# A decoder of two layers on eight cores: keys and values of the first cross attention placed behind the time mix, its weights loaded first, another bank for a query

## The chip, the cores and the metric

The kernel runs on the 8 cores of one Trainium2 chip. Each core takes one of the 8 batch rows and computes all of it; the cores don't talk to each other. The time is the device time in microseconds of the slowest core.

## What is computed

One row has 100 tokens of 512 channels (`x`) and a context of 722 tokens of 384 channels (`ctx_768`). Six stages follow one another, each with a norm before it and a residual sum after it, all in fp32:

```python
x = x + _L0_attn_ref(_layernorm(x), ...)            # RWKV time mix and channel mix
x = x + _L0_xattn_ref(_layernorm(x), ctx_768, ...)  # cross attention, 16 heads of 32
x = x + _L0_ffn_ref(_layernorm(x), ...)             # 8 experts, 2 chosen
x = x + _L1_attn_ref(_layernorm(x), ...)            # retention
x = x + _L1_xattn_ref(_layernorm(x), ctx_768, ...)  # cross attention, 16 heads of 64
x = x + _L1_ffn_ref(_layernorm(x), ...)             # 6 quantised layers
```

The change lies in the first two stages and the fifth. In the first, with h the normed input and hp the same one token earlier:

```python
k = (h * mix_k + hp * (1 - mix_k)) @ w_tk
v = (h * mix_v + hp * (1 - mix_v)) @ w_tv
r = sigmoid((h * mix_r + hp * (1 - mix_r)) @ w_tr)
x = x + r * _wkv(time_decay, time_first, k, v)       # a scan over the 100 tokens
x = x + sigmoid(cr @ w_cr) * (square(relu(ck @ w_ck)) @ w_cv)
```

In the second, `k = key_value @ Wk + bk` and `v = key_value @ Wv + bv` need only the context, so they can be computed at any time before the attention's scores.

## The kernel before

Every engine has a program written out by hand, and semaphores order them. What an engine is given runs in the order of its program, so a piece of work that waits holds all that is behind it.

**Loads.** SP issues nearly all transfers, on one queue. Weights come as blocks of 512 columns (1 MB, a `kv` block 0.79 MB) into a ring of seven places. `stream` (line 62) lists the blocks in the order of loading, `places` (line 81) says which earlier block each follows in its place, and `load_block` waits for that block's release before it issues. The first seven need no release. SP's program (from line 1655) issues x, the identity, the first half of the context, Wk, the parameters, w_tk, w_tv, w_tr, the second half of the context, Wv, and the first two MLP blocks.

**Keys and values.** `KeysValues` (line 756 on) cuts the keys of the first attention into eight groups (four channel chunks by two halves of the context), each three fp32 matmuls of 128 x 362 or 128 x 360 into one PSUM bank, and the values into six groups of three matmuls of 128 x 512 (the last of 82 rows). The trace has two records for an fp32 matmul, so a group is six records. Groups 0 to 7 are keys, 8 to 13 values. They use banks 6, 5 and 7 in turn; a group waits until ACT has copied the group three before it. The class also serves the second attention, with 28 groups in banks 6, 7, 4, 5.

**PE's order in the first part** (`TimeMix.tensor` at line 289 and PE's program from line 1684): seven warm-up matmuls on the identity (`keep_warm`), group 0, the four transposes of the normed input (L238) into bank 3, group 1, the products with w_tk and w_tv (L251, 32 records each), groups 2 and 3, the product with w_tr, groups 4 to 7, the transposes back (`tensor_back`, L308), group 8, the channel mix's transposes, group 9, its MLP (L260 in fp32 for the first products, L492 in split pairs after), groups 10 and 11, then the first attention: its transposes, the query's product into bank 7, and the scores, with group 12 ahead of the second scores and group 13 ahead of the third.

**The others.** DVE turns the transposed input into `tm_h` (L349), mixes it (L270, L274), copies k (L357) and runs the scans to L411; PE's transposes back wait for that. In the channel mix it does the norm (L214 to L220, with one step on POOL, L226), `tm_h` again (L729) and the mix. ACT copies the groups out (L840 for keys, L847 for values), between its steps of the scans (L317 to L333), in the order that `beside_scans` sets; ahead of its first function and at changes it loads a table.

**Second attention.** `CrossAttention.tensor` (line 1165) transposes the normed input into bank 3, calls `fill(0)` (here the low-rank factors of the last stage and value groups 24 and 25), waits for ACT's copy of the turned input, and multiplies it with two query blocks into the banks `q_banks`. Before each it waits until the last group that used the bank has been copied:

```python
        self.q_banks = (7,) if biases else (7, 6)
...
            pe.wait_ge(self.sem("kv"), self.core.kv.last_use(self.q_banks[i]))
```

Group 24 is in bank 6, group 25 in bank 7. Bank 3 holds no group; the attention's output projection goes there at its end.

## Time and profile before

| | us |
|---|---|
| median of 3 runs (489.8 to 492.01) | 491.77 |
| the profiled execution's own time | 486.92 |
| its span on core 1, the slowest | 485.1 |
| spans of the other cores | 481.6 to 484.9 |
| PE busy | 458.2 (94%) |
| DVE busy | 328.2 (68%) |
| ACT busy | 281.2 (58%) |
| mean rate of the transfers | 229 GB/s |

The profile is of one execution, on the slowest core. Its times count from the start of the span. PE's busy time holds the waits inside a stream of matmuls whose ends are modelled, so its share is no measure of how near PE is to its peak. A line number is that of the helper which issues the instruction.

### The profile page before, as it was taken

What the parts mean: (1) busy time and instruction counts of PE and PEld (TensorE: products, weight loads), DVE (VectorE), ACT (ScalarE), POOL (GpSimd) and SP (SyncE); (2) the same over time, 40 slices, a digit from 0 to 9 for tenths busy, and PEclk for the clock granted to TensorE, in tenths of its full rate; (3) what the DMA queues carried; (4) which work ended last, traced back from release to release, by engine and by line L of the source; (5) the groups of instructions that cost most, each with busy time, mean ns of one, the idle gap of its engine ahead of it and who ended that gap; (6) DMA issues with size and microseconds to landing.
All of it is one profiled execution on the core that took longest, in us unless ns stands there. A gap on an engine that the chain in (4) does not pass through costs nothing.

```text
span 485.1 us, 6876 instructions; the slowest of 8 cores (481.6 to 485.1 us)
## 1 busy us (share of the span) xinstructions
PE 458.2 (94%) x2667; PEld 320.7 (66%) x2667; DVE 328.2 (68%) x424; ACT 281.2 (58%) x368; POOL 172.8 (36%) x71
## 2 busy tenths in 40 slices
PE   2899999999999999999999999998999999999996
PEld 2684475566777777777777777768898786664332
DVE  3478784599469898999899989883022125645754
ACT  0271772678379888988898889843143216631111
POOL 1000000820004465656575757500004123840880
PEclk9999999999999999999999999999999999999999
DMA  7995497070099999999999999999375206626220
GB/s 191 333 324 210 140 303 251 1 259 4 3 328 332 328 325 342 348 351 335 353 327 331 334 351 346 344 336 250 66 251 183 86 1 200 230 75 196 84 89 18
DMA packets 19532, 111.08 MB, mean 229 GB/s; under 512 B 2312, under 2 KB 3336, under 8 KB 7724
## 3 DMA queue, kind: packets, MB, share of 16 engines
q1 hardware_dynamic: 19500, 110.63, 68.7%
q8 instruction: 22, 0.36, 0.3%
q14 instruction: 10, 0.08, 0.1%
HBM read 110.42 MB, written 0.20 MB: 228 GB/s over the span
## 4 chain that ended last, share of the span: by engine, by line
PE 75%; DVE 8%; DMA 7%; ACT 4%; issue 3%; POOL 3%; SPq 0%; POOLq 0%; DVEq 0%; ACTq 0%
PE ps L492 35%; PE ps L825 7%; DMA ring<-in_kv 5%; PE ps L251 5%; PE ps L822 4%; PE ps L936 4%; PE ps L963 4%; PE ps L950 3%; PE ps L260 3%; PE ps L238 3%; PE ps L1183 2%; DMA ring<-in_qw 2%; PE ps L1562 2%; POOL ring L1490 1%; POOL ring L1493 1%
## 5 line engine op out<-in xcount | busy, mean ns | idle before, releaser
L477 DVE TENSOR_TENSOR pairs<-ring,pairs 128x2048 fp32r<-128x2048 f32 x67 | 160.5, 2403 | 17.9 <-ACT pairs L469 16.9
L469 ACT ACTIVATE pairs<-ring 128x2048 fp32r<-128x2048 f32 x70 | 133.6, 1913 | 7.3 <-PE ps L492 7.0
L632 POOL TENSOR_TENSOR hp<-hg,hp 128x400 fp32r<-128x400 f32 x29 | 82.6, 2848 | 79.0 <-ACT hp L566 79.0
L492 PE MATMUL ps<-pairs,hp 128*100 128x512 f32 x432 | 107.4, 398 | 0.6 <-DVE hp L574 0.5
L492 PE MATMUL ps<-pairs,xp 128*100 128x512 f32 x396 | 97.2, 394 | 0.0
L492 PEld LDWEIGHTS ps<-pairs,hp 128*100 128x100 f32 x432 | 68.3, 165 | 26.0 <-DVE hp L574 1.9
L492 PEld LDWEIGHTS ps<-pairs,xp 128*100 128x100 f32 x396 | 64.9, 164 | 26.4 <-issue 0.5
L226 POOL TENSOR_TENSOR rstd<-mv,power 100x1 f32<-100x1 f32 x11 | 6.1, 554 | 187.9 <-DVE mv L218 187.9
L1077 DVE TENSOR_SCALAR_CACHE_REDUCE pr<-ps 100x724 f32<-100x724 f32 (+1 forms) x32 | 27.9, 909 | 13.7 <-PE ps L936 13.7
L1490 POOL TENSOR_SCALAR ring<-ring 128x2048 f32<-128x2048 int32 x5 | 26.9, 5370 | 18.4 <-DMA ring<-in_qw 18.1
L541 ACT ACTIVATE hs<-ps 100x512 f32<-100x512 f32 x36 | 21.5, 598 | 13.6 <-PE ps L492 13.4
L1493 POOL TENSOR_TENSOR ring<-ring 128x2048 f32<-128x2048 f32 x5 | 22.8, 4556 | 12.2 <-DMA ring<-in_scales 11.8
L936 PE MATMUL ps<-kt,qh 64*100 64x361 f32 (+2 forms) x128 | 23.4, 483 | 2.0 <-DVE pr L1077 1.3
L1562 PE MATMUL ps<-ring,xt 128*100 128x512 f32 x48 | 22.1, 602 | 3.4 <-ACT xt L1580 1.6
L1033 ACT ACTIVATE pr<-pr,nmax 100x722 f32<-100x722 f32 x16 | 14.3, 894 | 18.6 <-DVE pr L1077 18.6
L847 ACT ACTIVATE vv<-ps 128x512 f32<-128x512 f32 (+1 forms) x18 | 10.6, 592 | 24.5 <-PE ps L825 24.5
L1020 ACT ACTIVATE pt<-ps 128x500 f32<-128x500 f32 (+1 forms) x40 | 17.6, 482 | 7.8 <-PE ps L950 7.8
L963 PEld LDWEIGHTS ps<-pt,vv 128*32 128x32 f32 (+1 forms) x384 | 16.7, 123 | 7.9 <-ACT pt L1020 7.2
L251 PE MATMUL ps<-xt,ring 128*128 128x100 f32 x160 | 18.5, 276 | 3.5 <-ACT xt L1396 1.8
L822 PE MATMUL ps<-ctx_t,ring 128*128 128x362 f32 (+1 forms) x48 | 17.2, 512 | 4.8 <-DMA ring<-in_kv 4.8
L963 PE MATMUL ps<-pt,vv 128*32 128x100 f32 (+1 forms) x384 | 19.7, 251 | 1.5 <-ACT pt L1020 1.4
L251 PEld LDWEIGHTS ps<-xt,ring 128*128 128x128 f32 x160 | 18.1, 192 | 4.3 <-issue 2.2
(202 smaller groups left out, 669.2 us busy)
## 6 DMA issues: line engine op xcount, KB each, us to landing
ring<-in_w SPq DMA_DIRECT2D x85, 1024.0 KB, 11.3
ring<-in_qw SPq DMA_DIRECT2D x6, 1024.0 KB, 8.8
ring<-in_scales SPq DMA_DIRECT2D x24, 256.0 KB
ring<-in_kv SPq DMA_DIRECT2D x6, 768.0 KB, 13.5
lb<-in_lora_b SPq DMA_DIRECT2D x4, 384.0 KB, 14.9
ctx_t<-in_ctx SPq DMA_DIRECT2D x1, 543.0 KB, 7.7
ctx_t<-in_ctx SPq DMA_DIRECT2D x1, 540.0 KB, 17.4
bo_row<-in_bo SPq DMA_DIRECT2D x2, 200.0 KB
```

The lines of the kernel that those rows point to most:

```text
L251: last = pe.matmul(m.ps[:, bank, c * S:(c + 1) * S], m.slot(b)[:, k, c * P:(c + 1) * P], src[:, k, :], start=k == 0, stop=k == KC - 1)
L469: ins = act.activation(self.pair(i)[:, 0, part], m.slot(self.raw[i])[:, part], ACT.Copy)
L477: eng.tensor_tensor(self.pair(i)[:, 1], m.slot(self.raw[i]), self.pair(i)[:, 0].bitcast(F32), ALU.subtract).then_inc(self.split(i)[0], 1)
L492: last = pe.matmul(self.m.ps[0:S, bank, :], src[:, a, k, :], w[:, b, k, :], start=start and k == 0 and a == b, stop=stop and k == KC - 1 a ...
L632: pool.tensor_tensor(self.hp[:, t % 2, 1], self.hg[:, t % 2], self.hp[:, t % 2, 0].bitcast(F32), ALU.subtract).then_inc(self.sem("h_low"), 1)
L822: last = pe.matmul(m.ps[:, bank, 0:part.stop - part.start], w[pw][:, k, c * P:(c + 1) * P], ctx[pc][:, k, part], start=first, stop=final)
L825: last = pe.matmul(m.ps[0:self.rows(j), bank, :], ctx[pc][:, k, j * P:j * P + self.rows(j)], w[pw][:, k, :], start=first, stop=final)
L936: last = pe.matmul(self.scores(j)[:, n, 0:part.stop - part.start], self.qh[rows, p, :], self.kv.kt[rows, c, part], start=True, stop=True)
L963: last = pe.matmul(m.ps[r:r + D, self.value_bank(p), c * S:(c + 1) * S], self.kv.vv[:, k, self.head(p, j), :], self.pt[:, j * KVC + k, :], ...
L1077: dve.tensor_scalar(to, self.scores(j), least, None, op, ALU.min, accum_out=self.nmax(p, j)).then_inc(self.sem("scores"), 1)
L1490: own(pool.tensor_scalar(q, q.bitcast(I32), 7.5, None, ALU.subtract))
L1562: last = pe.matmul(self.bank(i), m.xt[:, k, :], m.slot(self.q[i])[:, k, :], start=False, stop=k == KC - 1)
```

## The change

It has four parts.

1. The time mix's three blocks come first in `stream`. SP issues x, the identity, the parameters, w_tk, w_tv, then the context's first half and Wk, then w_tr and the rest as before.
2. PE's order in the first part is now: eight warm-up matmuls, the transposes of the normed input, twelve warm-up matmuls, the products with w_tk and w_tv, groups 0 and 1, the product with w_tr, groups 2 to 5, two thirds of group 6, the transposes back, the last third of group 6, group 7, the channel mix's transposes, groups 8 and 9, its MLP, groups 10 and 11. `KeysValues.tensor` takes a range of the three matmuls of a group (`chunks`); it waits for the bank ahead of the first and signals after the last. ACT copies groups 0 and 1 where it copied 2 and 3, and 2 to 7 where it copied 4 to 7.
3. In the first attention, group 12 goes by thirds: one behind the transposes, one ahead of the first scores (a new call, for this attention alone), one ahead of the second scores. Group 13 stays ahead of the third.
4. The second attention's first query goes to bank 3 in place of 7. What it does behind its transposes is now a function of its own, with the same content.

```diff
 def stream():
-    blocks = [("kv", "Wk")] + [("w", n) for n in ("w_tk", "w_tv", "w_tr")] + [("kv", "Wv")]
+    blocks = [("w", n) for n in ("w_tk", "w_tv", "w_tr")] + [("kv", "Wk"), ("kv", "Wv")]
...
 class TimeMix:
...
         pe.wait_ge(m.sem("const_load"), 16)
-        keep_warm(m, pe, 7, 7)
-        beside(0)
+        keep_warm(m, pe, 7, 8)
         pe.wait_ge(m.sem("tm_norm"), 1)
         to_channels(m, pe, m.xn, 3).then_inc(m.sem("tm_turn"), 1)
-        beside(1)
+        keep_warm(m, pe, 7, 12)
         for i, b in enumerate(self.blocks):
             if i == 2:
-                beside(2)
+                beside()
...
 class KeysValues:
...
-    def tensor(self, pe, lo, hi):
+    def tensor(self, pe, lo, hi, chunks=(0, KX)):
...
-            if g >= n:
+            if g >= n and chunks[0] == 0:
                 pe.wait_ge(m.sem(f"{self.name}_kv"), g - n + 1)
...
-            for k in range(KX):
+            for k in range(*chunks):
...
-            last.then_inc(m.sem(f"{self.name}_kv_mm"), 1)
+            if chunks[1] == KX:
+                last.then_inc(m.sem(f"{self.name}_kv_mm"), 1)
...
 class Attention:
...
+        if self.clip:
+            fill(0)
         for i in range(N + lag - 1):
             if 1 <= i <= lag:
                 fill(i)
...
 class CrossAttention:
...
-        self.q_banks = (7,) if biases else (7, 6)
+        self.q_banks = (7,) if biases else (3, 6)
...
         to_channels(m, pe, m.xn, 3).then_inc(self.sem("x_turn"), 1)
-        fill(0)
+        beside_turn()
...
                 sp.dma_start(m.ident[:, :], d["ident"]).then_inc(m.sem("const_load"), 16)
-                sp.dma_start(m.ctx_t[:, :, KPARTS[0]], d["ctx"][:, :, KPARTS[0]]).then_inc(m.sem("ctx_load0"), 16)
-                m.load_block(sp, AT["kv", "Wk"])
                 sp.dma_start(m.par[:, :], d["params"]).then_inc(m.sem("param_load"), 16)
                 m.load_block(sp, AT["w", "w_tk"])
                 m.load_block(sp, AT["w", "w_tv"])
+                sp.dma_start(m.ctx_t[:, :, KPARTS[0]], d["ctx"][:, :, KPARTS[0]]).then_inc(m.sem("ctx_load0"), 16)
+                m.load_block(sp, AT["kv", "Wk"])
                 m.load_block(sp, AT["w", "w_tr"])
...
-                tm.tensor(pe, lambda i: kv0.tensor(pe, *((0, 1), (1, 2), (2, 4))[i]))
-                kv0.tensor(pe, 4, 8)
+                tm.tensor(pe, lambda: kv0.tensor(pe, 0, 2))
+                kv0.tensor(pe, 2, 6)
+                kv0.tensor(pe, 6, 7, (0, 2))
                 tm.tensor_back(pe)
-                kv0.tensor(pe, 8, 9)
-                cmix.tensor(pe, lambda pe: kv0.tensor(pe, 9, 10))
+                kv0.tensor(pe, 6, 7, (2, KX))
+                kv0.tensor(pe, 7, 8)
+                cmix.tensor(pe, lambda pe: kv0.tensor(pe, 8, 10))
                 kv0.tensor(pe, 10, N0 - 2)
-                x0.tensor(pe, lambda i: kv0.tensor(pe, *((N0 - 2, N0 - 2), (N0 - 2, N0 - 1), (N0 - 1, N0))[i]))
+
+                def values(i):
+
+                    if i < 3:
+                        kv0.tensor(pe, N0 - 2, N0 - 1, (i, i + 1))
+                    else:
+                        kv0.tensor(pe, N0 - 1, N0)
+
+                x0.tensor(pe, lambda i: values(i + 1), lambda: values(0))
...
-                    if i == 0:
-                        act.wait_ge(m.sem("param_load"), 16)
+                    if i == 2:
                         kv0.scalar(act, 0, 2)
-                    if i == 2:
-                        kv0.scalar(act, 2, 4)
                     if i == 4:
-                        kv0.scalar(act, 4, 8)
+                        kv0.scalar(act, 2, 8)
```

## Rows read from the trace of the kernel before

**Rows 1.** The page's chain that ended last: shares of the span by engine.

```profile
...
PE 75%; DVE 8%; DMA 7%; ACT 4%; issue 3%; POOL 3%; SPq 0%; POOLq 0%; DVEq 0%; ACTq 0%
...
```

**Rows 2.** PE in order of time, core 1 (start us, us, instruction, count, [idle before]).

```profile
...
4.21 3.35 PE L232 MATMUL ps<-ident 128*128 128x128 f32 x14 [4.21 <-DMA ident<-in_ident]
12.37 3.90 PE L822 MATMUL ps<-ctx_t,ring 128*128 128x362 f32 x6 [4.81 <-DMA ring<-in_kv]
...
16.46 2.02 PE L822 MATMUL ps<-ctx_t,ring 128*128 128x362 f32 x6
19.71 7.39 PE L251 MATMUL ps<-tm_a,ring 128*128 128x100 f32 x64 [1.24 <-DVE tm_a L274]
...
34.16 7.45 PE L822 MATMUL ps<-ctx_t,ring 128*128 128x360 f32 x24
41.93 0.64 PE L308 MATMUL ps<-ident,tm_a 128*100 128x128 f32 x4 [0.32 <-DVE tm_a L411]
...
45.70 0.56 PE L238 MATMUL ps<-ident,xn 100*128 100x100 f32 x4 [0.55 <-DVE xn L220]
...
49.27 1.10 PE L260 MATMUL ps<-ring,tm_a 128*100 128x512 f32 x2 [0.41 <-DVE tm_a L274]
```

**Rows 3.** PE in order of time, core 6, the first 20 us.

```profile
...
9.92 3.96 PE L822 MATMUL ps<-ctx_t,ring 128*128 128x362 f32 x6 [2.79 <-DMA ring<-in_kv]
...
14.34 2.69 PE L822 MATMUL ps<-ctx_t,ring 128*128 128x362 f32 x6
17.64 2.59 PE L251 MATMUL ps<-tm_a,ring 128*128 128x100 f32 x21 [0.60 <-DVE tm_a L274]
```

**Rows 4.** Span and granted clock of two cores.

```profile
...
core 1: 485.1 us, clock 0.999
...
core 6: 481.6 us, clock 0.998
...
```

**Rows 5.** Core 1 by stretches: length, busy by engine, PEclk, DMA share, GB/s.

```profile
...
0.00:8.00 8.00, 3.35 (x14) 3.06 (x14) 3.20 (x13) 0.00 (x0) 1.23 (x7) 1.00 0.59 143
8.00:12.00 4.00, 0.00 (x0) 0.00 (x0) 0.55 (x1) 0.00 (x0) 0.16 (x1) 1.00 1.00 286
12.00:20.00 8.00, 6.39 (x18) 3.69 (x19) 3.19 (x11) 2.41 (x3) 0.00 (x0) 1.00 0.99 337
...
```

**Rows 6.** Core 1, DVE and ACT in order of time, 0 to 50 us.

```profile
...
8.19 0.55 DVE L220 TENSOR_SCALAR xn<-u,mv,rstd 100x512 f32<-100x512 f32 x1 [0.67 <-POOL rstd L226]
...
16.36 1.28 ACT L840 ACT_TABLE_LOAD   x1 [16.36 <-PE ps L822]
...
16.74 1.25 DVE L349 TENSOR_SCALAR tm_h<-ps,par 128x100 f32<-128x100 f32 x4 [8.00 <-PE ps L238]
...
27.10 0.87 ACT L320 ACTIVATE wkv_t<-wkv_t 128x800 f32<-128x800 f32 x1 [1.75 <-DVEq L368]
...
```

**Rows 7.** Core 1, the stretch of the channel mix, columns as in rows 5.

```profile
...
49.27:78.18 28.91, 28.82 (x113) 17.32 (x114) 20.67 (x17) 18.92 (x22) 0.00 (x0) 1.00 0.75 249
...
```

**Rows 8.** Transfer issued 2.32 us into the span: count, KB, us to landing.

```profile
...
ring<-in_kv SPq DMA_DIRECT2D x1, 768.0 KB, 9.9
```

**Rows 9.** PE in order of time, core 1, 77 to 98 us.

```profile
...
78.01 5.31 PE L825 MATMUL ps<-ring,ctx_t 128*128 128x512 f32 x12
...
84.45 3.79 PE L251 MATMUL ps<-xt,ring 128*128 128x100 f32 x32 [0.78 <-ACT xt L1193]
88.91 1.46 PE L936 MATMUL ps<-kt,qh 64*100 64x362 f32 x8 [0.67 <-DVE qh L1216]
...
93.07 1.46 PE L936 MATMUL ps<-kt,qh 64*100 64x362 f32 x8
...
```

**Rows 10.** DVE in order of time, core 1, 88 to 98 us.

```profile
...
91.52 0.92 DVE L1077 TENSOR_SCALAR_CACHE_REDUCE pr<-ps 100x724 f32<-100x724 f32 x1
...
```

**Rows 11.** PE in order of time, core 1, second attention's query.

```profile
...
387.42 7.36 PE L251 MATMUL ps<-xt,ring 128*128 128x100 f32 x64 [0.89 <-ACT vv L847]
...
```

**Rows 12.** What SP waited for, 100 to 310 us: us in total, times, longest.

```profile
...
SPq L191 <- DVE pairs L477: 152.5, 56, 9.8
...
```

More of the change, by code:

```diff
@@ L1163, in sem, with tensor @@
         return self.m.sem(f"{self.name}_{n}")
-    def tensor(self, pe, fill):
+    def tensor(self, pe, fill, beside_turn):
         m = self.m
@@ L1696, in _, with beside_turn @@
                 ret.tensor(pe, lambda pe, i: kv1.tensor(pe, CUTS[i], CUTS[i + 1]))
-                def beside(i):
-                    if i == 0:
-                        ffn.turn_factors(pe)
-                        kv1.tensor(pe, N1 - 4, N1 - 2)
-                        pe.wait_ge(m.sem("f_factor"), 2)
-                    else:
-                        kv1.tensor(pe, N1 - 2, N1)
-                x1.tensor(pe, beside)
+                def beside_turn():
+                    ffn.turn_factors(pe)
+                    kv1.tensor(pe, N1 - 4, N1 - 2)
+                    pe.wait_ge(m.sem("f_factor"), 2)
+                x1.tensor(pe, lambda i: kv1.tensor(pe, N1 - 2, N1), beside_turn)
                 ffn.tensor(pe)
@@ L1712, in beside_scans @@
                 def beside_scans(i):
-                    if i == 0:
-                        act.wait_ge(m.sem("param_load"), 16)
+                    if i == 2:
                         kv0.scalar(act, 0, 2)
-                    if i == 2:
-                        kv0.scalar(act, 2, 4)
                     if i == 4:
-                        kv0.scalar(act, 4, 8)
+                        kv0.scalar(act, 2, 8)
                 def beside_heads(i):
```

## The prediction

> **What bounds the kernel now.** I read the span of each core first, then the chain that ended last, then PE's order of time for the first 50 us with DVE's and ACT's beside it, then the transfers, then the two attention stages. The chain is 75% PE [rows 1], so what moves the end is an idle or slow stretch of PE. Idle before the time mix's product weighs in full: core 6 began its product at 17.64 where core 1, the slowest, began at 19.71 [rows 2, 3], and core 6's span is 3.5 us shorter [rows 4].
>
> In the first part PE stands as follows [rows 2]. Seven warm-up matmuls (14 records) take 3.35 us from 4.21. Then it is idle for 4.81 us until the context and Wk have landed at 12.3. The normed input is ready at 8.19 + 0.55 = 8.74 [rows 6], but its transposes are queued behind group 0 and DVE's tm_h runs only at 16.74. From tm_h to the first product it is 19.71 - 16.74 = 2.97 us. From there PE has hardly a gap: waits of 0.32, 0.55 and 0.41 us up to 49.27 [rows 2], and 28.82 of the next 28.91 us busy [rows 7].
>
> **The change part by part.**
>
> *1. Time mix first.* The input's transposes no longer stand behind a key group. They start at 8.77 and take 0.5 to 0.9 us. tm_h then runs at 9.4 and the first product could start at 9.4 + 2.97 = 12.4. The parameters must be there by 9.4, and w_tk by 12.4. Queue bytes: x 0.21, identity 0.07, parameters 0.11, w_tk 1.05, w_tv 1.05, context half 0.56, Wk 0.79, w_tr 1.05 MB. In the old order Wk ended at 1.61 MB in the queue and landed at 12.23 (issue at 2.32 and 9.9 us [rows 8]); by then 8 us x 143 + 4 x 286 + 0.2 x 337 GB/s = 2.36 MB had moved [rows 5]. A block so lands when 0.7 MB beyond its end has moved. By that: parameters (0.38 + 0.7 = 1.08 MB) at 7.6 us, w_tk (1.43) at 11.4, w_tv (2.48) at 14.7, Wk (3.82) at 18.7, w_tr (4.87) at 21.8. Needed: 9.4, 12.4, 16, 19.6, 23.3. All in time, Wk with 1 us to spare. Later blocks keep their place in the queue.
>
> But twelve warm-up matmuls now stand between the transposes and the product. They are 24 records. At 3.35/14 = 0.239 us [rows 2] they take 5.7 us and end at 15.1; at half that they end at 12.2 and cost nothing. That gives a start of 12.4 to 15.1. Before the transposes PE has now run 3.8 us of warm-up and idled 0.7, in place of 3.35 and 4.81; core 6 idled only 2.8 us, and its pace was still low until well into its key group 1 (2.69 us against 2.02) [rows 2, 3], 5.7 us after it took up work. Neither end is excluded; as no row has a gap as short as 0.7 us at this point, I take the middle, 13.8. **Term: 19.7 - 13.8 = 5.9 us less** (4.6 to 7.3).
>
> ACT's first operation is now the one on tm_k, so the table load of 1.28 us [rows 6] falls behind tm_k instead of under the key groups. ACT sat idle for 1.75 us before its next step of the scans at 27.10 [rows 6], which covers it: nothing; 1.3 us if that idle were gone.
>
> *2. The groups moved behind.* Between the start of the product and the channel mix's first product (19.71 to 49.27, 29.56 us) PE had six key and two value groups; now all eight key groups and groups 8 and 9 stand there. Key groups are 7.45/4 = 1.86 us, or 1.82 from start to start [rows 2]; two value groups 5.31 us, 5.15 without the last record's tail [rows 9]. Step by step, in the old clock relative to 19.71: six key groups and three products end at 41.5 as before, two thirds of group 6 add 1.2, so the transposes back start at 42.7 instead of 41.93: DVE, ready at 41.9, is now 0.75 late. The rest of group 6 and group 7 (0.6 + 1.8) end at 45.6, under DVE's norm, which now ends at 46.4 instead of 45.65, so PE idles 0.8. Groups 8 and 9 (5.15 us) run from 46.85 to 52.0, where the mixed input is ready at 50.0. The channel mix's product starts at 52.0 instead of 49.27. **Term: 2.75 us more.** From there to 78.18 PE is saturated [rows 7], and ACT and DVE, less late than PE, don't add. With the ends: 2.4 if 0.3 us of DVE's lateness in that stretch goes, 3.1 if ACT's copy of group 9 comes in before the weights' split. SP waits for Wk's slot until group 7 is done, 4 us later on this clock; the block loaded there is first wanted 10 us on, and a load takes about 6: nothing.
>
> *3. First attention.* Group 12 in thirds of 5.31/6 = 0.89 us. The first goes where PE waits 0.78 us for the turned input, the second where it waits 0.67 us for the query [rows 9], which makes the first scores 0.2 us late. The last third follows them; then PE waits for DVE's two fetches, which ended at 91.52 + 0.92 = 92.44 and now end at 92.65 [rows 10]. The second scores start there instead of at 93.07 behind the whole group. **Term: 0.3 us less** (0 to 0.4).
>
> *4. Second attention.* Its first query went to bank 7, last used by value group 25, so PE sat 0.89 us until ACT had copied that group [rows 11]. Bank 3 is free once the turned input is copied, long before. The second query, in bank 6, waits for group 24's copy, done by then. **Term: 0.9 us less** (0.9 to 1.05, with the pipelined end).
>
> *Sum:* -5.9 + 2.75 - 0.3 - 0.9 = -4.35. The profiled execution took 486.92 us (span 485.1), so 482.6 by its own time; the median of the three runs shown is 491.77, 4.85 higher, and I carry the difference over: 487.4. A measurement of this kernel can tell about 0.5%, 2.5 us, from no change.
>
> Does it pass through to the end? In the expert stage SP waits for slots 56 times, 152.5 us in total [rows 12]: it is paced by the consumers, which start earlier with all else.
>
> **The rivals.**
>
> *A, the forecast:* start between 12.4 and 15.1, so 3.0 to 5.8 us less, 486.0 to 488.7.
>
> *B, the pace stays low longer.* If the break of 0.7 us and the transposes undo the first warm-up, the low pace lasts from 9.4 as long as it did on core 6 (5.7 us), to 15.1: all twelve warm-up matmuls at 0.239 us a record, the slow transposes and first matmuls of the product another 0.5 us, gain 4.6 - 0.5 - 2.75 + 0.3 + 0.9 = 2.55 and so 489.2. For it: core 6 [rows 3]. Against: the second stretch of work follows the first by only 0.7 us. The Trainium skill, in "TensorE: Matmul & The Clock Gate", Part 1, says that the low level is the default state and that only sustained activity lifts it; by that alone B would be the outcome, at 489.2. No row of this trace settles it.
>
> *C, a late block.* With the middle start Wk is needed at 21.0 and due at 18.7. Were it 4 to 5 us late, PE would stand 1.7 to 2.7 us before key group 0, and the gain of 4.35 would fall to about 2.2: 489.6. For it: cores land blocks over 2 us apart (12.37 and 9.92 [rows 2, 3]), and five large transfers are in flight together. Against: core 1 is already the late one.
>
> *D, slower.* The product waits for w_tk. If transfers issued together share the queue instead of being served in order, w_tk lands with the four issued behind it, at about 21.8. The change pays until the product starts at 19.7 - (2.75 - 0.3 - 0.9) = 18.2, less for every us past it; at 21.8 it costs 3.6 us: 495.4. Against: Wk landed at 12.2 with the time mix's three blocks of 3.15 MB in the queue behind it [rows 8], when no more than 0.7 MB past its own end had moved.
>
> *E, the gain does not arrive.* The earlier start is given back in the expert stage, if its transfers are bound by bandwidth and not by slots: only the second attention's 0.9 us remain, 490.9. Against: [rows 12] and core 6's shorter span.
>
> **How the numbers follow.** A 0.70, B 0.12, C 0.08, D 0.05, E 0.05. B and C lie near the 2.5 us bound; of B half counts as faster, of C none: faster 0.76, same 0.19, slower 0.05. A's own range is 486.0 to 488.7; with B and C, and the 1 us by which the shown runs scatter, 485.2 to 490.2.
>
> **What would show it.** In the profile after: transposes at 8.8, tm_h at 9.4 to 9.8, the first product between 12.4 and 15.1 (its start is the number most in doubt; warm-up records of 0.12 or 0.24 us say why); no wait of PE for transfers before 30 us; the transposes back right behind a key group, not behind DVE; the channel mix's first product some 32.3 us after the time mix's, not 29.6; from there to the end of the first attention the same distances; no wait for ACT's copy before the second attention's query. The forecast is wrong if PE waits for w_tk or Wk, or if the product's start moves by over 4 us and the end by under 2.

## The result and the profile after

The changed kernel took 485.89 us (median of 4 runs, 484.98 to 487.06); beside it the kernel before took 491.77 us (median of 3). The ratio is 0.9899, with a 95% interval of 0.9881 to 0.9917: faster by 5.0 us (0.0101 x 491.77), where 4.35 were forecast. The two medians lie 5.9 us apart, at the far end of that interval; what follows goes by the ratio. Medians, means of cores and ratios, here and in the first two lots below, leave out the executions in which the cores of one die ran slower at a lower granted clock, such as one of the kernel before at 553.76 us.

The profiled execution of the changed kernel took 486.01 us, with a span of 484.2 on core 4, the slowest; the one of before had 486.92 and 485.1. By the profiled pair alone the gain would be 0.9 us. The profiled execution of before is not one of the three timed ones and lies 2.9 us below the lowest of them, so the pair isn't a like comparison. Where the difference comes from is the main question of what follows.

The spans, and the chain that ended last with its costliest lines, to be held against [rows 1, 4]:

```profile
core 0: 479.6 us, clock 0.999
...
core 4: 484.2 us, clock 0.996
```

```profile
PE 78%; DMA 8%; DVE 5%; ACT 4%; POOL 3%; issue 2%; POOLq 0%; DVEq 0%; ACTq 0%
PE ps L491 31%; PE ps L825 8%; PE ps L251 6%; PE ps L822 6%; PE ps L937 4%; PE ps L964 4%; DMA ring<-in_kv 4%; DMA ring<-in_w 3%; PE ps L951 3%; PE ps L1565 3%; PE ps L238 3%; PE ps L260 3%; PE ps L1186 2%; PE ps L232 1%; ACT pairs L468 1%
```

The granted clock is full as before. DMA has 8% of the chain, where it had 7%, although the first wait for Wk is gone. In the kernel before, `ring<-in_kv` stood in the chain twice: 9.91 us for Wk and 15.40 us for a block near the end of the expert stage. Of these only the second block is left, with 17.04 us, and 16.72 us of a `ring<-in_w` a little earlier are new.

PE in order of time on core 4, to be held against [rows 2]:

```profile
4.27 3.78 PE L232 MATMUL ps<-ident 128*128 128x128 f32 x16 [4.27 <-DMA ident<-in_ident]
8.87 0.93 PE L238 MATMUL ps<-ident,xn 100*128 100x100 f32 x4 [0.81 <-DVE xn L220]
9.59 4.33 PE L232 MATMUL ps<-ident 128*128 128x128 f32 x24
13.76 7.29 PE L251 MATMUL ps<-tm_a,ring 128*128 128x100 f32 x64
20.88 3.84 PE L822 MATMUL ps<-ctx_t,ring 128*128 128x362 f32 x12
24.56 3.71 PE L251 MATMUL ps<-tm_a,ring 128*128 128x100 f32 x32
28.11 8.68 PE L822 MATMUL ps<-ctx_t,ring 128*128 128x362 f32 x28
36.62 0.60 PE L307 MATMUL ps<-ident,tm_a 128*100 128x128 f32 x4
37.06 2.59 PE L822 MATMUL ps<-ctx_t,ring 128*128 128x360 f32 x8
40.35 0.56 PE L238 MATMUL ps<-ident,xn 100*128 100x100 f32 x4 [0.71 <-DVE xn L220]
40.75 5.34 PE L825 MATMUL ps<-ring,ctx_t 128*128 128x512 f32 x12
```

The reader is to see three things. The wait of 4.81 us for Wk has gone, and the product starts at 13.76 instead of 19.71. No row in this stretch is released by a weight transfer. And the transposes back (36.62) stand right behind a key group, without the 0.32 us for DVE.

The same on core 0, where the second lot of warm-up matmuls ran at half the time for each record:

```profile
4.64 3.51 PE L232 MATMUL ps<-ident 128*128 128x128 f32 x16 [4.64 <-DMA ident<-in_ident]
9.24 0.56 PE L238 MATMUL ps<-ident,xn 100*128 100x100 f32 x4 [1.09 <-DVE xn L220]
9.64 2.87 PE L232 MATMUL ps<-ident 128*128 128x128 f32 x24
12.90 7.39 PE L251 MATMUL ps<-tm_a,ring 128*128 128x100 f32 x64 [0.39 <-DVE tm_a L274]
```

On cores 0, 2, 5 and 7 the 24 records took 2.87 us (0.120 each) and the product waits 0.4 us for DVE; on the others they took 4.25 to 4.89 us and the product stands behind them. Its start so lies between 12.35 and 14.41, with a mean over the cores of 13.24 (before 18.99).

The first attention on core 4, to be held against [rows 9]:

```profile
79.74 0.51 PE L238 MATMUL ps<-ident,xn 100*128 100x100 f32 x4
80.09 1.05 PE L825 MATMUL ps<-ring,ctx_t 128*128 128x512 f32 x2
80.99 3.81 PE L251 MATMUL ps<-xt,ring 128*128 128x100 f32 x32
84.64 1.05 PE L825 MATMUL ps<-ring,ctx_t 128*128 128x512 f32 x2
85.61 1.46 PE L937 MATMUL ps<-kt,qh 64*100 64x362 f32 x8
87.01 1.12 PE L825 MATMUL ps<-ring,ctx_t 128*128 128x512 f32 x2
89.16 1.46 PE L937 MATMUL ps<-kt,qh 64*100 64x362 f32 x8 [1.03 <-DVE pr L1080]
```

The thirds fill the two waits of 0.78 and 0.67 us, and the second scores start 8.17 us after the query's product, in place of 8.62 (93.07 - 84.45).

Up to here the gain is whole. Landmarks of the two profiled executions over the eight cores, means in us; the last column is the difference:

| stretch | before | after | |
|---|---|---|---|
| start of the time mix's product | 18.99 | 13.24 | -5.75 |
| from there to the channel mix's first product | 29.56 | 32.22 | +2.65 |
| to the first attention's query | 35.17 | 35.05 | -0.12 |
| to the warm-up ahead of the expert stage | 46.18 | 45.73 | -0.45 |
| to the retention's first product | 203.25 | 204.99 | +1.74 |
| to the second attention's query | 52.97 | 51.92, on cores 2 and 4 53.55 | -1.05, +0.58 |
| to the end | 97.7 | 97.6 | -0.1 |

Of 3.67 us that the warm-up ahead of the expert stage comes earlier, 1.74 are gone at the retention's first product. ACT's order of time on core 4 shows what stands there (its first row answers to the table load of [rows 6]):

```profile
0.72 1.28 ACT L316 ACT_TABLE_LOAD   x1 [0.72 <-PEq L1885]
...
320.16 1.47 ACT L784 ACTIVATE kv_high<-ring 128x1536 fp32r<-128x1536 f32 x1
328.52 1.49 ACT L784 ACTIVATE kv_high<-ring 128x1536 fp32r<-128x1536 f32 x1 [6.89 <-DMA ring<-in_kv]
330.03 1.28 ACT L1396 ACT_TABLE_LOAD   x1
...
331.43 1.18 ACT L843 ACTIVATE kt<-ps 128x362 f32<-128x362 f32 x3
332.49 0.52 ACT L1399 ACTIVATE xt<-ps 128x400 f32<-128x400 f32 x1
```

ACT has to split the second weight block of the second attention's keys and values (`kv1.high(1)`), and waits 6.89 us for its transfer. Behind that wait in its queue stand a table load, three copies of key groups, and the copy of the retention's turned input. PE waits for that copy. What PE waited for, in total, times, longest:

```profile
PE ps L251 <- ACT xt L1399: 2.8, 1, 2.8
```

The kernel before has the same chain on core 1: a transfer wait of 5.87 us and 1.78 us of PE ahead of the retention's product.

```profile
329.91 1.49 ACT L785 ACTIVATE kv_high<-ring 128x1536 fp32r<-128x1536 f32 x1 [5.87 <-DMA ring<-in_kv]
334.44 7.39 PE L251 MATMUL ps<-xt,ring 128*128 128x100 f32 x64 [1.78 <-ACT xt L1396]
```

It isn't new, it is 1.0 us longer on both. Core 4 pays once more: after its 2.78 us of waiting the product took 9.02 us instead of 7.39.

```profile
333.06 9.02 PE L251 MATMUL ps<-xt,ring 128*128 128x100 f32 x64 [2.78 <-ACT xt L1399]
```

By stretches (length, busy by engine, PEclk, DMA share, GB/s) the granted clock stands at 0.58 there, between its two levels because the stretch holds both:

```profile
333.00:336.00 3.00, 2.94 (x16) 2.94 (x16) 0.00 (x0) 0.37 (x2) 0.00 (x0) 0.58 1.05 207
336.00:342.00 6.00, 6.00 (x51) 6.00 (x51) 0.57 (x1) 0.00 (x0) 0.00 (x0) 0.92 0.79 174
```

### The profile page after: what moved, and what is told of

The parts are those of the page before. It is cut to its first block, busy times and chain, and to the rows that moved or that the text cites. A ratio compares the mean times of both kernels' runs of the same rounds, so it can differ in the third digit from the quotient of the medians.

```text
span 484.2 us, 6928 instructions; the slowest of 8 cores (479.6 to 484.2 us)
## 1 busy us (share of the span) xinstructions
PE 462.3 (95%) x2693; PEld 326.4 (67%) x2693; DVE 327.5 (68%) x424; ACT 281.5 (58%) x368; POOL 172.7 (36%) x71
## 4 chain that ended last, share of the span: by engine, by line
PE 78%; DMA 8%; DVE 5%; ACT 4%; POOL 3%; issue 2%; POOLq 0%; DVEq 0%; ACTq 0%
PE ps L491 31%; PE ps L825 8%; PE ps L251 6%; PE ps L822 6%; PE ps L937 4%; PE ps L964 4%; DMA ring<-in_kv 4%; DMA ring<-in_w 3%; PE ps L951 3%; PE ps L1565 3%; PE ps L238 3%; PE ps L260 3%; PE ps L1186 2%; PE ps L232 1%; ACT pairs L468 1%
## 5 line engine op out<-in xcount | busy, mean ns | idle before, releaser
L251 PE MATMUL ps<-xt,ring 128*128 128x100 f32 x160 | 20.1, 290 | 2.8 <-ACT xt L1399 2.8
L251 PEld LDWEIGHTS ps<-xt,ring 128*128 128x128 f32 x160 | 19.8, 206 | 3.9 <-ACT xt L1399 3.1
L232 PE MATMUL ps<-ident 128*128 128x128 f32 x112 | 17.6, 320 | 4.3 <-DMA ident<-in_ident 4.3
## 6 DMA issues: line engine op xcount, KB each, us to landing
ring<-in_w SPq DMA_DIRECT2D x85, 1024.0 KB, 12.4
```

The source lines that it names most:

```text
L251: last = pe.matmul(m.ps[:, bank, c * S:(c + 1) * S], m.slot(b)[:, k, c * P:(c + 1) * P], src[:, k, :], start=k == 0, stop=k == KC - 1)
```

## The experiments

**Theory.** The four terms of the sum hold as priced and shift all that is behind them. The 1.74 us at the end of the expert stage come from one late transfer in front of ACT's split, and moving that split away gives them back. **Rivals.** The expert stage takes an earlier start back, because its transfers are bound by the clock time at which they can be moved (rival E); or the order of PE's work, not that of the loads, makes the gain; or the terms are really of another size and only happen to add up.

Kernels were run in three lots, each on one chip and beside the kernel before. The mean of cores is the mean of the eight spans, over the same executions: it rests on eight times as many values as the time of the slowest core, and scatters less.

| kernel | median us | mean of cores | ratio to before, 95% |
|---|---|---|---|
| first lot: before | 515.52 | 512.1 | |
| changed kernel again | 512.05 | 508.5 | 0.9931 (0.9919 to 0.9944) |
| bank undone | 513.57 | 509.8 | 0.9956 (0.9942 to 0.9969) |
| first part alone | 513.50 | 510.3 | 0.9963 (0.9948 to 0.9977) |
| loads in the old order | 516.32 | 512.4 | 1.0016 (1.0005 to 1.0028) |
| second lot: before | 488.28 | 484.7 | |
| bank alone | 487.85 | 483.6 | 0.9986 (0.9967 to 1.0005) |
| warm-up 9 and 6 | 483.75 | 479.4 | 0.9901 (0.9880 to 0.9922) |
| split behind the copy | 480.48 | 477.6 | 0.9844 (0.9821 to 0.9867) |
| expert stage delayed | 486.40 | 482.1 | 0.9959 (0.9939 to 0.9980) |

### The changed kernel again (no edit)

> The changed kernel again, as the measure for the other three. Theory (the transfers of the expert stage bind its end): product of w_tk at 12.3 to 14.5 us on all cores, channel mix's product 32.2 us after it, and from the warm-up ahead of the expert stage to the retention's first product 1 to 2 us more than before, so that of 3.7 us gained ahead of the expert stage about 2 arrive; ratio to before 0.990 to 0.996. Rival (all of it arrives, the longer expert stage was chance): that stretch as long as before, 203 us on the mean, ratio 0.988 to 0.990.

The chip of this lot grants less. Core 1 of this run by stretches: length, busy by engine, PEclk, DMA share, GB/s.

```profile
20.00:90.00 70.00, 69.83 (x267) 43.25 (x267) 43.75 (x66) 34.64 (x43) 2.48 (x4) 0.89 0.67 230
135.00:330.00 195.00, 194.55 (x835) 143.63 (x834) 152.88 (x107) 149.99 (x149) 81.79 (x40) 0.83 0.92 315
```

The same stretch of the changed kernel in the first comparison:

```profile
135.00:330.00 195.00, 193.47 (x928) 140.84 (x926) 173.65 (x117) 163.86 (x159) 103.39 (x42) 1.00 0.99 335
```

At 0.83 PE gets through fewer matmuls (835 records in place of 928), the transfers have a smaller share (0.92 in place of 0.99, 315 GB/s), and the late block comes in time. ACT splits the two blocks one behind the other, without a wait for a transfer:

```profile
348.50 2.85 ACT L784 ACTIVATE kv_high<-ring 128x1536 fp32r<-128x1536 f32 x2
```

PE doesn't wait ahead of the retention's product on any core, although the split stands ahead of the copy here too. So it isn't the split's own 1.49 us that holds PE at full clock. This lot can price the parts, but can't show the transfer wait; that its ratio falls in the range expected from that wait says nothing for it. The gain is 3.5 us by the median, 3.6 by the mean of the cores, less than the 5.0 of the first comparison. From the time mix's product to the channel mix's first product it is 34.7 to 35.3 us, 2.5 to 3.1 over the 32.2 at full clock. The kernel before has no trace in this lot; what the moved groups cost at a lower clock is read in the third lot.

### The second query's bank undone

```diff
-        self.q_banks = (7,) if biases else (3, 6)
+        self.q_banks = (7,) if biases else (7, 6)
```

> The second attention's first query in bank 7 again. Theory: PE waits 0.9 us for the copy of group 25 as before, from the retention's first product to the query's 53.0 us and not 51.9, nothing later takes it up: 1.0 us slower than the changed kernel. Rival (the scores have a later wait behind which it hides): under 0.3 us.

From the retention's first product to the second attention's query it is 54.4 to 54.9 us instead of 53.4 to 53.5, and the kernel takes 1.5 us more by the median, 1.3 by the mean of the cores. Nothing of the bank's gain is lost on the way.

### The first part alone: bank and thirds undone

```diff
-                    if i < 3:
-                        kv0.tensor(pe, N0 - 2, N0 - 1, (i, i + 1))
-                    else:
+                    if i == 2:
+                        kv0.tensor(pe, N0 - 2, N0 - 1)
+                    elif i == 3:
                         kv0.tensor(pe, N0 - 1, N0)
```

> Parts 3 and 4 undone: group 12 whole ahead of the second scores, bank 7 again. Theory: warm-up ahead of the expert stage 0.45 us later than in the changed kernel, query of the second attention another 1.0 us; if the expert stage's end is bound by transfers, only some of the 0.45 shows at the retention. Total 1.0 to 1.5 us slower than the changed kernel. Rival: the thirds cost as much as they fill, total 1.0.

From the first query to the warm-up ahead of the expert stage it is 46.2 us on cores 4 to 7 and 46.6 to 46.7 on cores 0 to 3, against 45.73 with thirds (46.3 on two cores). The mean of the cores is 0.5 us above the kernel with the bank alone undone, as the landmark wants. The median shows little of it (513.50 against 513.57): 0.5 us is below what the slowest core's time can tell. The mean of the cores splits the 3.6 us into 1.8 for the first part, 0.5 for the thirds and 1.3 for the bank.

### The loads in the old order, PE's order kept

```diff
-    blocks = [("w", n) for n in ("w_tk", "w_tv", "w_tr")] + [("kv", "Wk"), ("kv", "Wv")]
+    blocks = [("kv", "Wk")] + [("w", n) for n in ("w_tk", "w_tv", "w_tr")] + [("kv", "Wv")]
...
+                sp.dma_start(m.ctx_t[:, :, KPARTS[0]], d["ctx"][:, :, KPARTS[0]]).then_inc(m.sem("ctx_load0"), 16)
+                m.load_block(sp, AT["kv", "Wk"])
                 sp.dma_start(m.par[:, :], d["params"]).then_inc(m.sem("param_load"), 16)
                 m.load_block(sp, AT["w", "w_tk"])
                 m.load_block(sp, AT["w", "w_tv"])
-                sp.dma_start(m.ctx_t[:, :, KPARTS[0]], d["ctx"][:, :, KPARTS[0]]).then_inc(m.sem("ctx_load0"), 16)
-                m.load_block(sp, AT["kv", "Wk"])
```

> PE's order as changed, but context and Wk loaded ahead of the parameters and the time mix's blocks as before. Theory (blocks land in queue order, when some 0.7 MB beyond their end have moved): w_tk ends at 2.8 MB and lands at 15 to 16 us, the product starts there instead of at 12.3 to 14.5, and DVE's tm_h waits for the parameters until 12.5; ahead of the expert stage 1.5 to 3 us of the gain are gone; total 1 to 3 us slower than the changed kernel. Rival (transfers in flight share the queue): the order of issue matters little, product at most 0.5 us later.

The whole gain is gone and 0.8 us more. DVE's `tm_h` and PE in order of time on core 5:

```profile
12.10 1.25 DVE L348 TENSOR_SCALAR tm_h<-ps,par 128x100 f32<-128x100 f32 x4 [3.45 <-DMA par<-in_params]
...
9.43 4.27 PE L232 MATMUL ps<-ident 128*128 128x128 f32 x24
16.36 10.34 PE L251 MATMUL ps<-tm_a,ring 128*128 128x100 f32 x64 [2.66 <-DMA ring<-in_w]
26.53 3.84 PE L822 MATMUL ps<-ctx_t,ring 128*128 128x362 f32 x12
```

Two loads come late. The parameters hold DVE's `tm_h` on every core (to 10.9 to 12.9 us, where it ran at 9.2 to 10.1), and w_tk, 1.05 MB, now lands behind the context and Wk. On cores 0, 2, 3 and 5 the product waits for w_tk in the end, 2.66 us here; on the other four for DVE, that is for the parameters. Its mean start is 15.46 us against 13.20, 2.25 us more. On five cores it then runs at the low pace in part, here 10.34 us against 7.29, so that from the product to the channel mix it is 36.45 against 35.01 in the mean, 1.44 more. Together 3.7 us of the 3.9 by which the cores' mean rises.

So the new order of PE's work pays only with the new order of the loads. This kernel still has the thirds and the bank, 1.8 us together in this lot, and is 0.3 us behind before by the mean of the cores: the first part's new order of work alone loses some 2 us. The converse, the new order of the loads with the old order of work, was not run.

### The bank alone, on the kernel before

```diff
-        self.q_banks = (7,) if biases else (7, 6)
+        self.q_banks = (7,) if biases else (3, 6)
```

> The kernel before with the second attention's first query in bank 3: part 4 alone, and a trace of the old first part beside the others. Theory: 1.0 us faster than before (1.3 where the granted clock is below 1.00 and ACT's copy comes later), ratio 0.997 to 0.998; PE in one run from the value groups into the query. Rival: ratio 0.999 to 1.000, the wait comes back at the first scores.

By the ratio this is inconclusive: its interval holds 1. The trace is clearer: 51.91 us from the retention's product to the query on all eight cores instead of 52.97, and the mean of the cores falls by 1.1 us (484.7 to 483.6), in 12 and 22 runs.

### Warm-up matmuls 9 and 6 instead of 8 and 12

```diff
-        keep_warm(m, pe, 7, 8)
+        keep_warm(m, pe, 7, 9)
...
-        keep_warm(m, pe, 7, 12)
+        keep_warm(m, pe, 7, 6)
```

> Nine warm-up matmuls ahead of the input's transposes and six behind them, in place of eight and twelve. Theory (twelve at the low pace hold the product on the cores where the pace has not risen): the product starts at 12.2 to 13.0 us on every core; where the pace is still low its first matmuls are slow, so of 1.5 us that the slow cores wait some 0.5 to 1 is won; the slowest core 0.5 to 1.0 us earlier at the channel mix's product. Rival (fewer warm-up matmuls leave the pace low longer, on more cores): product as early, but its 64 records take over 8.5 us on most cores, no gain.

PE on core 0:

```profile
9.31 1.68 PE L232 MATMUL ps<-ident 128*128 128x128 f32 x12
12.61 7.39 PE L251 MATMUL ps<-tm_a,ring 128*128 128x100 f32 x64 [1.61 <-DVE tm_a L274]
```

and on core 2:

```profile
9.07 1.53 PE L232 MATMUL ps<-ident 128*128 128x128 f32 x12
12.32 9.02 PE L251 MATMUL ps<-tm_a,ring 128*128 128x100 f32 x64 [1.73 <-DVE tm_a L274]
```

No core's product stands behind the warm-up any more: all start at 12.32 to 12.81, behind DVE. That is the 12.4 that the prediction gave as the earliest start. Core 2 pays for the pause with the low pace, 9.02 us, and has 33.89 us to the channel mix. What twelve cost is read from the start of the transposes to the product: 4.7 to 5.45 us on the slow cores of the kernels with 8 and 12, 4.02 here where only the transposes were slow. So the twelve cost 0.7 to 1.4 us where they ran slow, and six cost 1.6 us on one core in eight. At the channel mix's first product it is 0.4 us in the mean (45.03 against 45.45 in the first comparison).

The kernel is also this lot's nearest to the changed one, which was not run in it, and answers the question of the expert stage. Against the bank alone, in the same lot, the warm-up ahead of the stage comes 4.08 us earlier in the mean (125.81, 129.89), the retention's product 4.28 us (329.15, 333.42), and the mean span is 4.2 us shorter. All of the earlier start arrives. Nor is the block later behind it: ACT's wait for it is 5.26 us here, in the mean over the cores, 5.47 with the bank alone, 5.20 in the profiled execution of before, and 6.44 only in that of the changed kernel.

### The split behind the copy

```diff
-                act.wait_ge(m.sem("moe_h_low"), E * NJ)
-                act.wait_ge(m.sem("moe_b_mm"), E * NJ - 1)
-                kv1.high(act, 1)
-                ret.scalar(act, lambda i: kv1.scalar(act, CUTS[i], CUTS[i + 1]))
+                def between(i):
+                    if i == 1:
+                        act.wait_ge(m.sem("moe_h_low"), E * NJ)
+                        act.wait_ge(m.sem("moe_b_mm"), E * NJ - 1)
+                        kv1.high(act, 1)
+                    kv1.scalar(act, CUTS[i], CUTS[i + 1])
+
+                ret.scalar(act, between)
```

> The changed kernel with ACT's splitting of the second attention's second key block behind its copy of the retention's turned input, not ahead of it. ACT waits there for the last transfers of the expert stage. Theory (that transfer binds where the granted clock is 1.00): PE's wait of 2 to 3 us ahead of the retention's first product goes, 2 to 3 us faster than the changed kernel, and the first part's gain arrives; where the clock is granted at 0.83 in the expert stage the transfer has landed long before, and nothing or a few tenths change. Rival (the wait is DVE's norm or ACT's table load, not the transfer): the wait stays.

ACT on core 3, the slowest:

```profile
321.10 1.28 ACT L1396 ACT_TABLE_LOAD   x1
...
328.22 0.50 ACT L1399 ACTIVATE xt<-ps 128x400 f32<-128x400 f32 x1
328.61 1.49 ACT L784 ACTIVATE kv_high<-ring 128x1536 fp32r<-128x1536 f32 x1
```

and PE there:

```profile
329.52 7.28 PE L251 MATMUL ps<-xt,ring 128*128 128x100 f32 x64
```

The table load and the copy stand ahead of the split, and no wait is left in front of PE's product. From the warm-up to it it is 201.84 to 202.08 us on all eight cores, where the kernel with 9 and 6 has 202.57 to 204.12 and the changed kernel had 204.16 to 206.34. The slowest and the fastest core are 2.3 us apart (mean over the runs) in place of 4.1 to 4.4. This is the fastest kernel of the study: 1.56% below before, 1.8 us below the 9-and-6 kernel by the mean of the cores and 3.3 by the median. The two differ in the warm-ups too, and the kernel with the split moved reaches the expert stage 0.8 us later (126.61 against 125.81 in the mean); the changed kernel itself is not in this lot. With what the first lot shows of the split's own time, the late transfer is the cause of the wait, and it costs the slowest core most.

### Twelve more warm-up matmuls ahead of the expert stage

```diff
-                keep_warm(m, pe, 7, 12)
+                keep_warm(m, pe, 7, 24)
                 moe.tensor(pe)
```

> The changed kernel with 24 warm-up matmuls in place of 12 ahead of the expert stage's transposes: PE 2.4 us later there. Theory: where the granted clock is 1.00 the expert stage's end waits for transfers, which the delay does not hold up, so the retention's first product comes under 1.5 us later; at 0.83 it comes 2.4 us later. Rival (the stage is paced by PE at both): 2.4 us at both.

Core 0 needs 5.36 us from the warm-up's start to the stage's first transposes (125.21 to 130.57), where the changed kernel needs 3.29 (125.93 to 129.22): 2.07 us of real delay. At the retention's product it is 2.2 us (205.55 from the warm-up in the mean, against 203.34 in the 9-and-6 kernel of the same lot), and 2.7 at the end (482.1 against 479.4). Under 1.5 were expected; the rival came out. The rest is a second low pace, on cores 2 and 7:

```profile
333.71 10.44 PE L251 MATMUL ps<-xt,ring 128*128 128x100 f32 x64 [2.66 <-ACT xt L1399]
```

Were the stage bound by transfers that run on a time of their own, the delay would have vanished in the wait that stands at its end. It was passed on in full, and the wait was still there, 0.97 to 2.66 us on six cores. The loads move with the consumers who free their slots, and this one is late all the same. The comparison leans on the lot: against the changed kernel's trace of the first comparison, with its 204.99 us, the delay would show as 0.6 us only.

### Third lot: four kernels on a chip where cores differ

In this lot most cores had a granted clock of 0.93 to 0.97, of the kernel before too, so that no ratio is given; the medians of all executions were 503.96 before, 500.17, 503.99, 500.64 and 500.75 us in the order below.

> The changed kernel once more, as the measure for the three kernels beside it. All theories: ratio to the kernel before 0.989 to 0.991 on a chip at granted clock 1.00 in the expert stage (0.993 on one at 0.83 there). Time mix's product at 12.3 to 14.5 us, 32.2 us from it to the channel mix's product, 45.7 from the first query to the warm-up ahead of the expert stage, and 203.5 to 206.5 us from there to the retention's first product, behind a wait of PE of 1 to 2.8 us, if the late transfer of the retention's value block is what takes part of the gain; 202 to 203 if the first comparison was chance.

> The kernel before, with ACT's split of the second attention's second weight block moved behind the retention's copy of the turned input, and nothing else. Theory that this split's wait for its block holds the retention's first product in the kernel before too, only for a shorter time: 201.9 to 202.1 us from the warm-up to the retention's product on all cores (202.5 to 203.9 before), no wait of PE ahead of it, ratio 0.996 to 0.998, and the changed kernel with the same edit (0.9844) stands 5.5 to 6 us below this one. Rival, that the wait exists only behind the change: ratio 0.999 to 1.001, and the gap to the changed kernel with the edit is over 7 us, more than the terms of the sum.

> The changed kernel with the split moved and with 9 and 6 warm-up matmuls in place of 8 and 12. If the two work apart: product of the time mix at 12.3 to 12.8 us on all cores, 201.9 us from the warm-up to the retention's product, ratio 0.982 to 0.984, 0 to 1.2 us below the changed kernel with the split alone (0.9844). Rival: with six matmuls the low pace comes back on more cores (product 8.9 us long or more in place of 7.39), and the ratio is 0.985 or above.

> The changed kernel with the split moved and value group 12 of the first attention whole again, ahead of the second scores, as before the change. Term 3 of the sum, measured where no late transfer can take it up: from the first query to the warm-up ahead of the expert stage 46.2 us in place of 45.73, and the end later by the same 0.4 to 0.6 us, ratio 0.985 to 0.986 against 0.9844. Rival, that the expert stage takes the difference up as it took 1 to 2 us of the first part's: no difference at the retention's first product.

The edits of the second kernel and the third are the split's, on the kernel before, and the split's with the 9 and 6 on the changed one; the fourth has the split's and group 12 whole, as above. As time, the four can't be told apart further than that. No wait of PE stands ahead of the retention's product on any core of the four, so the split's move had nothing to take away. On cores 6 and 7 of the first kernel, at a clock of 0.99, ACT still waited 4.0 us for the block, and PE not at all:

```profile
324.95 1.49 ACT L784 ACTIVATE kv_high<-ring 128x1536 fp32r<-128x1536 f32 x1 [4.02 <-DMA ring<-in_kv]
```

So ACT has about 4 us to spare there on most cores, and PE waits for what the transfer is late beyond them (in the kernel before, 0.28 us behind 4.35 of ACT's on core 2, 1.78 behind 5.87 on core 1). Whether the kernel before would gain 1.5 to 2 us by it stays open; so does whether both edits together beat the split alone. With 9 and 6 the product started at 12.45 to 13.26 us, and again on one core of eight took 9.02 us.

The thirds, however, can be read. The fourth kernel on core 6:

```profile
82.24 3.81 PE L251 MATMUL ps<-xt,ring 128*128 128x100 f32 x32 [0.74 <-ACT xt L1196]
86.73 1.46 PE L937 MATMUL ps<-kt,qh 64*100 64x362 f32 x8 [0.67 <-DVE qh L1219]
88.12 2.84 PE L825 MATMUL ps<-ring,ctx_t 128*128 128x512 f32 x6
90.89 1.46 PE L937 MATMUL ps<-kt,qh 64*100 64x362 f32 x8
```

With group 12 whole the two waits are back, the second scores start 8.65 us after the query instead of 8.17, and the stretch to the expert stage is 46.21 us on all eight cores against 45.73: 0.48 us, whatever the core's clock. The first part can be read in part: from the time mix's product to the channel mix's, cores 0 to 2 need 31.3 us in the second kernel, with the old order, and 34.8 in the first, 3.5 more where full clock gives 2.65. At a lower clock the moved groups cost more.

## Why the prediction was right, and where not

**Term 1, the start of the product: right in mechanism, with luck in the size.** 13.76 was measured on the slowest core, 13.24 in the mean; 13.8 was said, between 12.4 and 15.1. The middle was a choice between two paces that no row decided, and the cores took both: 0.120 us a record throughout on four, low at first on four. Transposes at 8.87 and tm_h at 9.91 (said: 8.8, and 9.4 to 9.8; the slow transposes take 0.1 us more). No PE wait for a weight before 30 us. The parameters landed at 5.1 to 6.7 us (said 7.6) and Wk at 18.0 to 19.2 (said 18.7), so the landing times were good enough, and the kernel with the old loads shows what they were worth: 3.9 us.

**The step on the table load was wrong, and cost nothing.** It was said to fall behind tm_k under an idle stretch of ACT. It runs at 0.72 us, ahead of the first wait in ACT's program. Before the change it ran at 16.36, released by PE's key group 0, long after the parameters' landing at 12.54; what decides its place, no run shows.

**Term 2, the groups behind: right.** 32.16 to 32.27 us from product to product where 32.3 was said, so 2.65 more instead of 2.75. The parts are there too: the transposes back 22.86 us after the product's start (said 22.99), 0.71 us for DVE's norm (said 0.8), value groups 26.99 after (said 27.14).

**Term 3, the thirds: right in kind, too small.** 0.45 to 0.48 us measured, 0.3 said, 0.4 the far end. Both waits were filled and the scores wait for DVE's fetches as foreseen. The 0.2 us by which the first scores were to be late did show there (0.16), but not in the fetches: these ended 8.01 us after the query's start (89.00 - 80.99), as before (7.99), where 8.20 was worked out. The recorded rows gave 0.42 (93.07 - 92.65), of which 0.3 was taken without a reason given.

**Term 4, the bank: right.** 1.05 us by the trace, 1.1 and 1.3 by the mean of the cores in two lots; 0.9 to 1.05 said.

**The pass-through: right in the runs, on grounds that missed something.** The sum was -4.35; measured -5.0, in an interval of 4.1 to 5.9 (0.0083 and 0.0119 of 491.77). As a time, 485.89 lies in the range given, 485.2 to 490.2, but 0.1 below the forecast's own, 486.0 to 488.7. The count of SP's waits [rows 12] was read as "paced by the consumers", and that holds: a start 4.1 us earlier arrived as 4.3, and a delay of 2.07 as 2.2. Rival E as put, that an early start is given back, falls. But the same stage ran its transfers at a share of 0.99, and the second attention's second weight block was late for ACT before the change too (5.87 us of wait, and 1.78 of PE behind it). I had not followed PE's wait ahead of the retention back to it. When it goes, 1.8 us of the mean core and 3.3 of the median go with it.

The first argument of the prediction hides the same wait. Core 6's span was read as 3.5 us shorter because its product began 2.1 us sooner; the other 1.4 us stand in the expert stage, where PE waited 0.41 us and not 1.78 (202.44 against 203.81 us from the warm-up to the retention). Core 4 began as early as core 6, at 17.77, waited 1.55 us, and its span was only 1.9 us shorter than core 1's.

**The profiled pair stays half explained.** In it the product's start moved by 5.95 us on the slowest cores and the end by 0.9, which is what the prediction named as a sign of being wrong; the medians don't bear it out. 1.74 us were lost in the expert stage, in the second lot nothing. The wait for the late block is where the time went; why the block was later in that execution than in others, nothing here shows. Its lot was slower for the kernel before, 491.77 there and 488.28 in the second lot, and the profiled execution of before, at 486.92, was faster than any timed one of either. That also leaves the step open by which 4.85 us were carried from the profiled execution of before to its median: the execution after lies within 0.2 us of its own.

**Rival B** fell on four cores at once and came true in part on the others: the second lot of warm-ups took 4.25 to 4.89 us there, 1.4 to 2.0 over the 2.87 of the high pace, where all at the low pace would have been 2.9 over it. The Trainium skill says, in "TensorE: Matmul & The Clock Gate", Part 1, that the low level is the default and that the point where it ends varies from run to run with where the start falls. The traces agree: with one program, four cores had passed it by 9.7 us and four had not. **C and D** did not occur: no PE wait for Wk, w_tk or w_tr in the part.

## What to carry to other kernels

What the first product on the critical path needs goes first in the load queue, and the work that doesn't need it goes behind; here the second without the first lost time (512.4 against 512.1 us, with 1.8 us of other gains in it). A gain in an early stage is to be followed to each later place where an engine waits for a transfer, and there the question is what stands behind that wait in its queue: moving one split behind one copy brought 1.8 us of the cores' mean and 3.3 of the slowest core's time. Where the slowest of eight cores scatters, the mean of the cores' spans and the distance between two landmarks show half a microsecond that the time itself can't.

## What was not expected of the hardware

The same kernel ran on chips whose granted clock in the expert stage was 1.00 and 0.83, 486 and 512 us, and what bound the stage's end changed with it: at 1.00 PE waited 0.6 to 2.8 us for a late transfer, at 0.83 not at all. In the third lot it differed within one execution: cores 0 to 3 had a mean of 0.94 and 217.0 us from warm-up to retention, core 6 had 0.994 and 202.9.

A short wait can cost more than itself. Behind waits of 2.27 and 2.78 us the product took 9.02 us instead of 7.39, behind 2.35 and 2.66 us 9.02 and 10.44, behind 1.73 us 9.02 on one core; yet behind 2.50 us, behind 1.73 on four other cores of the same run, and behind 1.6, it took 7.39. The granted clock shows it, 0.58 over the first 3 us of the product on core 4, 0.50 (the 1.2 GHz level) over the first 2.3 us behind the wait of 2.66. It doesn't show the low pace at the start of the kernel: there it reads 1.00 while sixteen warm-up records take 3.78 us (0.236 each, where later ones take 0.120), and only the durations tell.
